# A decoder block of two attentions and a ternary feed-forward: the mask of the cross attention on GpSimd instead of VectorE, and new lists of steps for all engines

## The chip, the cores and the metric

One NeuronCore of a Trainium2 chip runs the whole kernel in one launch. The metric is the device time of one execution in microseconds; the median of the runs is given. The engines are called TensorE (PE; its weight loads PEld), VectorE (DVE), ScalarE (ACT), GpSimd (POOL) and SyncE (SP, which issues the loads and stores).

## What is computed

A decoder block on x (32 batches, 256 tokens, width 256, float32), post-norm, three parts:

```python
x = layernorm(x + self_attention(x))                 # 16 heads of 64, 4 key/value heads, rope, alibi bias, softmax over 256
x = layernorm(x + cross_attention(q=x, k=v=ctx, cell))
x = layernorm(x + ffn(x))                            # bitlinear: activations to 8 bits, ternary weights, silu(gate) * up, 1024 wide

# in cross_attention: 16 heads of 16, layernorm ahead of each of four projections, windows of 64 queries
mask = (i >= j) & (j != -1)          # each window sees itself and the window before it
mask = mask & (req == rek)           # and only keys with the same cell number (0 to 63) as the query
p = jnp.where(mask, p, jnp.finfo(p.dtype).min)
a = jax.nn.softmax(p, axis=-1)
```

## The kernel before

The kernel is written by hand on five engines with semaphores. A batch is 256 tokens, two tiles of 128. Every piece of work of a batch is a step with a name and, for some, a number, and every engine has its part of the step under the same name: `(S, 4)` is on TensorE the scores of head pair 4, on VectorE the addition of the alibi bias and the row maxima (L1046), on ScalarE the four exps with their sums (L1372).

The names that matter here, in the order of a batch:

- Self attention: X (split of the input in high and low halves, for the float32 products are made as three matmuls of halves), K, V, `Q, t, 1` and `Q, t, 2` (projection and rope of half the heads for token tile t), kT and qT (transposes), S 0 to 7 (scores of a head pair), R 0 to 15 (VectorE takes the reciprocal of the sums, L1053, and GpSimd scales the probabilities, L1464), T 0 to 15 (transposes of the probabilities on TensorE, copied out of PSUM by ScalarE, L1379), O 0 to 3 (probabilities times values), W (output projection), YS and X1 (norm, on GpSimd L1475 to L1484).
- Cross attention: C, CS and KV (keys and values of ctx), NX (transposes of the normed input), QX, QXT, KXT, mask (VectorE, L1142 to L1148), SX 0 to 3 (scores of a window; VectorE adds the mask and takes maxima, L1158; ScalarE takes eight exps, L1396), TX, OX, BX, OS, NO, PO.
- Feed-forward: FS, X2, QN, XQ (the quantised input transposed), G and U 0 to 3 (gate and up; ScalarE takes the tanh of G, L1417, VectorE multiplies in the up half, L1255), HS 0 and 1 (scale of the hidden values; GpSimd's multiplication is L1526), HT (their transposes; VectorE's conversion is L1274), D (down projection), ZS and out.

The order of work is written out in three tables: HEAD (the start), BODY (one turn, 27 times), and TAIL (the end). For each engine BODY lists steps with a lag: `(3, "XQ")` in turn `it` is XQ of batch it - 3, so four to five batches are under way at a time. `order(engine)` puts the three together, and each engine runs its list from first to last. An engine that comes to a step waits for the semaphores named in that step's code: `at("KXT_mm", b)` for another engine's part, `freed(...)` for the PSUM bank, which is handed on from the step that used it before in TensorE's list. PSUM has eight banks: scores 0 and 1, T 2, K/V/Q/TX 3, kT/qT/O/W 4, G with SX 5, U with SX 6, all others 7.

A step `fill` in HEAD and TAIL multiplies a matrix of ones with an identity, n matmuls of 256 columns into a bank that nobody reads (L718).

The mask is two tables of 128x128 per batch. In VectorE's step it is made from `cellk` (the keys' cell numbers on every partition), `cellqf` (the query's number, one column a tile) and `pen` (1 where the window forbids the key): not equal, or `pen`, times -1e30.

## Time and profile before

| | |
|---|---|
| median of 3 runs | 2224.98 us (2223.38 to 2226.06) |
| profiled execution | 2226.64 us, its span 2224.7 us |
| granted TensorE clock, mean | 0.996 |
| TensorE busy | 2139.7 us (96%), 19659 matmuls |
| TensorE weight loads | 1665.7 us (75%) |
| VectorE busy | 1906.7 us (86%), 7884 instructions |
| ScalarE busy | 1699.2 us (76%), 4746 |
| GpSimd busy | 1420.7 us (64%), 1670 |
| DMA, queue of SP | 85104 packets, 70.93 MB, 11.8% of 16 engines |

A busy share is an average over the start, 27 equal turns and the end. The rows further down are times from the start of the span: a start, a duration, the engine, the line of the kernel, the operation with what it writes and reads, and in brackets the idle time ahead of it with what ended it.

### The profile page before, as it was taken

The page shows a single profiled execution, that of the slowest core. Times are in us where ns is not written, and L with a number is a line of the kernel's source. Part 1 is how long each engine was busy: PE and PEld are TensorE (multiplying, and loading weights), DVE is VectorE, ACT ScalarE, POOL GpSimd, SP SyncE. Part 2 cuts the span into 40 slices and gives each one's busy share as a digit, 9 for nine tenths or more (in the row PEclk, how much of TensorE's full clock was granted, in tenths as well). Part 3 has the DMA queues.
Part 4 walks back from the last instruction along what each step waited for, and adds up shares of the span by engine and source line. Part 5 has one row for each costly group of instructions (what it writes and reads, how often), then busy time and mean ns, then how long its engine had stood idle before and what let it go on. Part 6 is the DMA issues. An engine that isn't in the chain of part 4 may idle for free. (4 is left out here: it accounts for less than half of the span.)

```text
span 2224.7 us, 58431 instructions
## 1 busy us (share of the span) xinstructions
PE 2139.7 (96%) x19659; PEld 1665.7 (75%) x19722; DVE 1906.7 (86%) x7884; ACT 1699.2 (76%) x4746; POOL 1420.7 (64%) x1670
## 2 busy tenths in 40 slices
PE   7899999999999999999999999999999999999986
PEld 6677777777777777777777777777777777777764
DVE  5778888888988889988888898888988888889876
ACT  4687778887778887777888777888777788877752
POOL 2566666666766666776666676666677666667531
PEclk9999999999999999999999999999999999999999
DMA  4010101101110110110110111011011111011100
GB/s 165 11 35 25 37 25 35 27 25 37 37 36 24 28 37 26 37 37 25 35 28 25 37 37 34 26 28 37 26 37 37 25 35 28 25 37 37 27 21 11
DMA packets 85399, 74.68 MB, mean 34 GB/s; under 512 B 18544, under 2 KB 79344, under 8 KB 85104
## 3 DMA queue, kind: packets, MB, share of 16 engines
q1 hardware_dynamic: 85104, 70.93, 11.8%
q8 instruction: 163, 2.67, 0.5%
q14 instruction: 132, 1.08, 0.2%
HBM read 45.72 MB, written 8.39 MB: 24 GB/s over the span
## 5 line engine op out<-in xcount | busy, mean ns | idle before, releaser
L1464 POOL TENSOR_TENSOR prob<-prob,precs 128x512 f32<-128x512 f32 x512 | 528.5, 1040 | 551.3 <-DVE precs L1053 548.0
L1372 ACT ACTIVATE prob<-prob,nmax 128x256 f32<-128x256 f32 x1024 | 508.6, 504 | 46.0 <-DVE nmax L1046 46.0
L1046 DVE CUSTOM_DVE_ANT_0 prob<-bank,alibi 128x256 f32<-128x256 f32 x1024 | 371.5, 419 | 23.3 <-PE bank L760 23.2
L1379 ACT COPY pT<-bank 128x512 f32<-128x512 f32 x512 | 302.8, 591 | 57.0 <-PE bank L644 55.8
L644 PE MATMUL bank<-ident,prob 128*128 128x128 f32 x2048 | 316.0, 277 | 3.5 <-ACT pT L1379 3.0
L1396 ACT ACTIVATE px<-px,nmx 128x128 f32<-128x128 f32 x1024 | 313.7, 398 | 6.2 <-DVE nmx L1158 6.2
L644 PEld LDWEIGHTS bank<-ident,prob 128*128 128x128 f32 x2048 | 231.1, 141 | 55.5 <-issue 39.2
L779 PE MATMUL bank<-pT,v_sb 128*64 128x256 f32 x2048 | 250.4, 387 | 4.0 <-DVE qq_lo L1037 3.6
L1158 DVE CUSTOM_DVE_ANT_0 px<-bank,mask 128x128 f32<-128x128 f32 x1024 | 226.4, 287 | 3.7 <-issue 1.7
L779 PEld LDWEIGHTS bank<-pT,v_sb 128*64 128x64 f32 x2048 | 137.2, 137 | 101.2 <-issue 39.9
L1460 POOL TENSOR_TENSOR qtok<-qtok,by_sin 128x512 f32<-128x512 f32 x128 | 164.7, 1287 | 56.0 <-DVE by_sin L1027 46.1
L1372 ACT ACTIVATION_READ_ACCUMULATOR prob<-prob,nmax 128x1 f32 x1024 | 198.2, 194 | 0.0
L660 PE MATMUL bank<-w_hi,x_hi 128*128 128x256 f32 (+1 forms) x512 | 190.5, 372 | 4.0 <-POOL x_lo L1444 1.5
L1417 ACT ACTIVATE hh<-bank,ax 128x512 f32<-128x512 f32 x128 | 88.2, 689 | 133.2 <-PE bank L891 133.1
L1457 POOL TENSOR_TENSOR qtok<-qtok,rope 128x512 f32<-128x512 f32 x128 | 164.9, 1288 | 33.4 <-ACT qtok L1353 33.4
L660 PE MATMUL bank<-w_lo,x_hi 128*128 128x256 f32 (+1 forms) x512 | 173.2, 338 | 0.0
L660 PE MATMUL bank<-w_hi,x_lo 128*128 128x256 f32 (+1 forms) x512 | 172.8, 337 | 0.0
L760 PE MATMUL bank<-kk_hi,qq_hi 64*128 64x256 f32 x1024 | 170.6, 330 | 1.5 <-DVE kk_lo L1032 1.0
L644 PE MATMUL bank<-ident,px 128*128 128x128 f32 x1032 | 160.2, 278 | 7.3 <-ACT px L1396 2.9
L1403 ACT COPY pTx<-bank 128x512 f32<-128x512 f32 x252 | 146.5, 581 | 12.6 <-PE bank L644 12.5
L790 PE MATMUL bank<-wo_hi,oT_hi 128*128 128x256 f32 x512 | 146.2, 286 | 0.0
L760 PE MATMUL bank<-kk_hi,qq_lo 64*128 64x256 f32 x1024 | 144.2, 278 | 0.0
(223 smaller groups left out, 5950.0 us busy)
## 6 DMA issues: line engine op xcount, KB each, us to landing
raw<-in_xT SPq DMA_DIRECT2D x32, 256.0 KB, 3.0
xtok<-in_x SPq DMA_DIRECT2D x32, 256.0 KB, 2.9
kx_tok<-in_ctx SPq DMA_DIRECT2D x32, 256.0 KB, 3.0
raw<-in_ctxT SPq DMA_DIRECT2D x32, 256.0 KB, 3.0
kx<-k_sin SPq DMA_DIRECT2D x256, 32.0 KB, 2.0
vs<-vx SPq DMA_DIRECT2D x64, 128.0 KB, 2.3
out_y<-x SPq DMA_DIRECT2D x31, 256.0 KB, 3.2
cellk<-in_cell SPq DMA_DIRECT2D x32, 64.0 KB, 3.8
```

The source lines that it names most:

```text
L644: last = nc.tensor.transpose(bank[:, n * P:(n + 1) * P], src, ident[:])
L660: last = mm(to, xs[:, k, t * P:(t + 1) * P], ws[:, k, cols], start=i == 0, stop=i == KT * 3 - 1)
L760: last = mm(psum[SCORES[c]][:, q * L:(q + 1) * L], qs[half, u % 2, m, q * P:(q + 1) * P], ks[half, p // 4, :], start=i == 0, stop=i == 2)
L779: last = mm(psum[bank][c * HD:(c + 1) * HD, m * L:(m + 1) * L], v_sb[:, k, g * HD:(g + 1) * HD], pT[:, m, c, k, :], start=k == 0, stop=k = ...
L1046: v.tensor_tensor_reduce(out=prob[:, (2 * p + q) % SLOTS, c, :], in0=psum[SCORES[c]][:, q * L:(q + 1) * L], in1=alibi[:, p % 2, :], scale= ...
L1158: v.tensor_tensor_reduce(out=px[:, s % 2, i, :], in0=psum[xscores(b)[r]][:, h * P:(h + 1) * P], in1=mask[:, s % 2, :], scale=-1.0, scalar= ...
L1372: nc.scalar.activation(prob[:, (2 * p + q) % SLOTS, c, :], prob[:, (2 * p + q) % SLOTS, c, :], ACT.Exp, bias=nmax[:, i:i + 1], scale=-1.0, ...
L1379: nc.scalar.copy(pT[:, p % 2, :, :, q * P:(q + 1) * P].rearrange("p c k n -> p (c k) n"), bank[:].rearrange("p (c n) -> p c n", c=4)).then ...
L1396: ins = nc.scalar.activation(px[:, s % 2, i, :], px[:, s % 2, i, :], ACT.Exp, bias=nmx[:, 8 * s + i:8 * s + i + 1], scale=-1.0)
L1457: g.tensor_tensor(heads, heads, rope[:, 0, t:t + 1, :].to_broadcast([P, 8, HD]), ALU.mult).then_inc(sem["q_cos"], 1)
L1460: g.tensor_tensor(qtok[:, t, :], qtok[:, t, :], by_sin[:], ALU.add).then_inc(sem["rot_sum"], 1)
L1464: g.tensor_tensor(prob[:, n % SLOTS, :, :], prob[:, n % SLOTS, :, :], precs[:, 2 * n:2 * n + 2].unsqueeze(2).to_broadcast([P, 2, L]), ALU. ...
```

## The change

The mask leaves VectorE's lists and code and becomes a step of GpSimd. There the compare gives 1 for equal, times 1e30, and a table `pen` of -1e30 or -2e30 is added. GpSimd's step waits for the last maxima of SX of the batch before. VectorE's KV waits for OX of the batch before, and GpSimd's ZS for the output of the batch before:

```diff
@@ VectorE @@
                         if t == 0:
                             dve.wait_ge(*landed("kx_filled", b - 1))
+                            dve.wait_ge(*at("OX_mm", b - 1, 1))
                             dve.wait_ge(*at("c_rstd", b))
...
-                    elif kind == "mask":
-                        dve.wait_ge(*landed("cell_loaded", b))
-                        v.tensor_copy(cellqf[:], cellq[:]).then_inc(sem["cellq_ready"], 1)
-                        dve.wait_ge(*at("cellq_ready", b))
-                        for t in range(TT):
-                            v.scalar_tensor_tensor(out=mask[:, t, :], in0=cellk[:, t, :], scalar=cellqf[:, t:t + 1], in1=pen[:, t, :],
-                                                   op0=ALU.not_equal, op1=ALU.max).then_inc(sem["pen_ready"], 1)
-                        dve.wait_ge(*at("pen_ready", b, 1))
-                        v.tensor_scalar(mask[:], mask[:], -BIG, None, ALU.mult).then_inc(sem["mask_ready"], 1)
@@ GpSimd @@
+                    elif kind == "mask":
+                        pool.wait_ge(*landed("cell_loaded", b))
+                        g.tensor_copy(cellqf[:], cellq[:]).then_inc(sem["cellq_ready"], 1)
+                        if b == 0:
+                            pool.wait_ge(later_loaded[0], 16 * len(later_loads[0]))
+                        pool.wait_ge(*at("sx_neg", b - 1, 31))
+                        pool.wait_ge(*at("cellq_ready", b))
+                        for t in range(TT):
+                            g.tensor_scalar(mask[:, t, :], cellk[:, t, :], cellqf[:, t:t + 1], BIG, ALU.is_equal, ALU.mult)\
+                                .then_inc(sem["pen_ready"], 1)
+                        pool.wait_ge(*at("pen_ready", b, 1))
+                        g.tensor_tensor(mask[:], mask[:], pen[:], ALU.add).then_inc(sem["mask_ready"], 1)
...
+                        pool.wait_ge(*at("out_ready", b - 1))
                         pool.wait_ge(*at("z_eps", b))
@@ the table @@
-    return dict(rope=f(rope), alibi=f(alibi), q_scale=f(q_scale), ropex=f(np.concatenate(ropex, axis=1)), pen=f(np.concatenate([first, second], axis=1)))
+    return dict(rope=f(rope), alibi=f(alibi), q_scale=f(q_scale), ropex=f(np.concatenate(ropex, axis=1)), pen=f(-BIG * (1.0 + np.concatenate([first, second], axis=1))))
```

HEAD, BODY and TAIL of all five engines are in a new order. Of TensorE's lists the middle of BODY and both ends read:

```diff
@@ BODY, "pe" @@
-        (1, 'T', 1), (1, 'S', 2), (1, 'T', 2), (3, 'PO'), (2, 'W', 1), (2, 'KV', 0), (1, 'V'), (1, 'qT', 2), (1, 'T', 3),
-        (1, 'S', 3), (2, 'KV', 1), (1, 'O', 0), (1, 'T', 4), (2, 'NX'), (0, 'K'), (3, 'XQ'), (1, 'T', 5), (1, 'S', 4),
-        (3, 'G', 0), (3, 'U', 0), (2, 'QX'), (1, 'T', 6), (1, 'qT', 3), (3, 'G', 1), (3, 'U', 1), (0, 'Q', 0, 1),
-        (2, 'KXT'), (1, 'T', 7), (3, 'G', 2), (3, 'U', 2), (1, 'S', 5), (1, 'O', 1), (1, 'T', 8), (3, 'G', 3),
+        (1, 'T', 1), (1, 'S', 2), (1, 'T', 2), (3, 'PO'), (2, 'W', 1), (1, 'T', 3), (2, 'KV', 0), (1, 'S', 3),
+        (1, 'qT', 2), (1, 'V'), (2, 'KV', 1), (1, 'O', 0), (2, 'NX'), (1, 'T', 4), (0, 'K'), (3, 'XQ'), (1, 'T', 5),
+        (1, 'S', 4), (3, 'G', 0), (1, 'qT', 3), (3, 'U', 0), (2, 'QX'), (3, 'G', 1), (1, 'T', 6), (0, 'Q', 0, 1),
+        (3, 'U', 1), (1, 'T', 7), (2, 'KXT'), (3, 'G', 2), (1, 'O', 1), (3, 'U', 2), (1, 'T', 8), (1, 'S', 5),
@@ HEAD, "pe", its first steps @@
-        (0, 'fill', 0, 38), (0, 'first', 0), (0, 'first', 1), (0, 'K'), (0, 'fill', 0, 8), (0, 'Q', 0, 1), (0, 'first', 2), (0, 'prep', 1), (0, 'fill', 0, 26), (0, 'prep', 2),
+        (0, 'fill', 0, 5), (0, 'first', 0), (0, 'first', 1), (0, 'fill', 0, 38), (0, 'fill', 0, 9), (0, 'fill', 0, 8),
+        (0, 'K'), (0, 'fill', 0, 26), (0, 'first', 2), (0, 'Q', 0, 1), (0, 'prep', 1), (0, 'prep', 2), (0, 'Q', 1, 1),
...
+        (0, 'prep', 3), (0, 'V'), (0, 'qT', 0), (0, 'fill', 6, 10), (0, 'fill', 6, 4), (0, 'kT'), (0, 'S', 0),
+        (0, 'fill', 0, 8), (0, 'fill', 6, 26), (0, 'qT', 1), (0, 'fill', 6, 9), (0, 'fill', 0, 24), (0, 'S', 1),
@@ TAIL, "pe" and "dve", their last steps @@
-        (31, 'fill', 3, 8), (31, 'G', 3), (31, 'U', 3), (31, 'fill', 3, 16), (31, 'HT', 0), (31, 'fill', 3, 8), (31, 'D', 0),
-        (31, 'fill', 3, 8), (31, 'HT', 1), (31, 'fill', 5, 4), (31, 'D', 1),
+        (31, 'U', 2), (31, 'G', 2), (31, 'fill', 3, 8), (31, 'U', 3), (31, 'G', 3), (31, 'HT', 0), (31, 'D', 0),
+        (31, 'HT', 1), (31, 'D', 1), (31, 'fill', 3, 8), (31, 'fill', 3, 16), (31, 'fill', 5, 4),
...
-        (31, 'U', 0), (31, 'U', 1), (31, 'HS', 0), (31, 'U', 2), (31, 'U', 3), (31, 'HS', 1), (31, 'HT', 0),
-        (31, 'D', 0), (31, 'HT', 1), (31, 'D', 1), (31, 'ZS'), (31, 'out'),
+        (31, 'X2'), (31, 'QN'), (31, 'XQ'), (30, 'ZS'), (31, 'U', 0), (31, 'U', 1), (31, 'HS', 0), (31, 'U', 2),
+        (31, 'U', 3), (31, 'HT', 0), (31, 'HS', 1), (31, 'D', 0), (31, 'HT', 1), (31, 'D', 1), (31, 'ZS'),
```

On VectorE, QN stands behind KV 1 instead of between the two KV, and R 8 behind U 1 instead of behind U 0.

ScalarE in the middle of a turn, before: the tanh of G 0, the exps of S 4, the tanh of G 1, the copy of T 6, qT 3, the copy of Q 0 1 and that of T 7.

```order
L1417 ACTIVATE hh<-bank,ax 128x512
L1372 ACTIVATE prob,psums<-prob,nmax 128x256 x4
L1417 ACTIVATE hh<-bank,ax 128x512
L1379 COPY pT<-bank 128x4x128
L1364 ACTIVATE qq_hi<-bank,q_scale 128x512
L1353 COPY qtok<-bank 128x512
L1379 COPY pT<-bank 128x4x128
```

The same place now, from the tanh of G 0 to the copy of T 7:

```order
L1422 ACTIVATE hh<-bank,ax 128x512
L1384 COPY pT<-bank 128x4x128
L1369 ACTIVATE qq_hi<-bank,q_scale 128x512
L1422 ACTIVATE hh<-bank,ax 128x512
L1384 COPY pT<-bank 128x4x128
L1377 ACTIVATE prob,psums<-prob,nmax 128x256 x4
L1358 COPY qtok<-bank 128x512
L1384 COPY pT<-bank 128x4x128
```

The exps of S 4 moved from ahead of G 1's tanh to behind the copy of T 6; qT 3 moved ahead of G 1.

GpSimd in the same stretch, before: X1 (two rows), K's sum, R 8 and R 9, QX, `Q 0 1` (two rows), R 10 and the scaling of HS 0.

```order
L1481 TENSOR_SCALAR x<-xtok,y_negm,y_rstd 128x256 x2
L1484 TENSOR_TENSOR x<-x,brow 128x512
L1451 TENSOR_TENSOR ktok<-ktok,by_sin 128x512
L1464 TENSOR_TENSOR prob<-prob,precs 128x512 x2
L1487 TENSOR_TENSOR qx_tok<-qx_tok,q_sin 128x512
L1457 TENSOR_TENSOR qtok<-qtok,rope 128x512
L1460 TENSOR_TENSOR qtok<-qtok,by_sin 128x512
L1464 TENSOR_TENSOR prob<-prob,precs 128x512
L1526 TENSOR_SCALAR hh<-hh,hs 128x1024
```

The same stretch now:

```order
L1456 TENSOR_TENSOR ktok<-ktok,by_sin 128x512
L1469 TENSOR_TENSOR prob<-prob,precs 128x512
L1486 TENSOR_SCALAR x<-xtok,y_negm,y_rstd 128x256 x2
L1489 TENSOR_TENSOR x<-x,brow 128x512
L1469 TENSOR_TENSOR prob<-prob,precs 128x512
L1492 TENSOR_TENSOR qx_tok<-qx_tok,q_sin 128x512
L1498 CAST cellqf<-cellq 128x2
L1504 TENSOR_SCALAR mask<-cellk,cellqf 128x128 x2
L1507 TENSOR_TENSOR mask<-mask,pen 128x256
L1543 TENSOR_SCALAR hh<-hh,hs 128x1024
L1462 TENSOR_TENSOR qtok<-qtok,rope 128x512
L1465 TENSOR_TENSOR qtok<-qtok,by_sin 128x512
```

X1 moved between R 8 and R 9, the mask stands behind QX, and HS 0 ahead of `Q 0 1`.

## Rows read from the trace of the kernel before

**Rows 1.** Windows: length, busy PE, PEld, DVE, ACT, POOL; PEclk; DMA share, GB/s.

```profile
1000.00:1400.00 400.00, 394.29 (x3658) 307.45 (x3664) 353.48 (x1495) 320.66 (x902) 269.43 (x315) 1.00 0.12 31
```

**Rows 2.** Timeline of PE, XQ of one turn to XQ of the next.

```profile
978.11 0.38 PE L653 MATMUL bank<-ident,q_sin 128*128 128x128 bf16 x4
...
1040.92 0.65 PE L644 MATMUL bank<-ident,prob 128*128 128x128 f32 x4
1041.68 0.63 PE L644 MATMUL bank<-ident,xtok 128*128 128x128 f32 x4
1042.06 0.36 PE L660 MATMUL bank<-w_hi,x_hi 128*128 128x256 f32 x1
...
1043.45 0.28 PE L660 MATMUL bank<-w_lo,x_hi 128*128 128x256 f32 x1
1043.80 0.38 PE L653 MATMUL bank<-ident,q_sin 128*128 128x128 bf16 x4
```

**Rows 3.** The same timeline, from T 6 to KXT.

```profile
1047.82 0.60 PE L644 MATMUL bank<-ident,prob 128*128 128x128 f32 x4
1048.26 0.60 PE L644 MATMUL bank<-ident,qtok 128*128 128x128 f32 x4
...
1049.12 0.60 PE L901 MATMUL bank<-wu,xqT 128*128 128x512 bf16 x2
...
1050.94 0.60 PE L644 MATMUL bank<-ident,kx_tok 128*128 128x128 f32 x4
```

**Rows 4.** Windows: from ScalarE's exps of SX 0 to D 0.

```profile
1063.14:1077.67 14.53, 14.06 (x160) 9.73 (x159) 13.35 (x88) 14.21 (x45) 8.64 (x8) 1.00 0.00 1
```

**Rows 5.** Timeline of DVE, the mask's first and last instruction.

```profile
1016.82 0.17 DVE L1142 CAST cellqf<-cellq 128x2 f32<-128x2 int32 x1
...
1017.66 0.29 DVE L1148 TENSOR_SCALAR mask<-mask 128x256 f32<-128x256 f32 x1
```

**Rows 6.** Timeline of ACT: S 4, G 1, T 6, the exps of SX 0.

```profile
1046.83 0.50 ACT L1372 ACTIVATE prob<-prob,nmax 128x256 f32<-128x256 f32 x1
...
1049.33 0.69 ACT L1417 ACTIVATE hh<-bank,ax 128x512 f32<-128x512 f32 x1 [0.43 <-PE bank L891]
1049.91 0.58 ACT L1379 COPY pT<-bank 128x512 f32<-128x512 f32 x1
...
1063.14 2.44 ACT L1396 ACTIVATE px<-px,nmx 128x128 f32<-128x128 f32 x8
```

**Rows 7.** Timeline of POOL, X1, R 8 with R 9, and HS 0.

```profile
1047.18 1.09 POOL L1481 TENSOR_SCALAR x<-xtok,y_negm,y_rstd 128x256 f32<-128x256 f32 x2 [0.21 <-issue]
1048.36 1.28 POOL L1484 TENSOR_TENSOR x<-x,brow 128x512 f32<-128x512 f32 x1
...
1050.85 2.05 POOL L1464 TENSOR_TENSOR prob<-prob,precs 128x512 f32<-128x512 f32 x2
...
1061.90 1.12 POOL L1526 TENSOR_SCALAR hh<-hh,hs 128x1024 f32<-128x1024 f32 x1
```

**Rows 8.** Timeline of DVE, start: the last split ahead of K.

```profile
7.50 0.69 DVE L1001 TENSOR_TENSOR w_lo<-px,w_hi 128x512 fp32r<-128x512 f32 x1
```

**Rows 9.** Timeline of PE, start: fill, Q 0 1, prep 1, fill.

```profile
3.07 6.48 PE L718 MATMUL bank<-ones,ident 128*128 128x256 bf16 x38 [3.07 <-POOL ident L1549]
...
14.23 0.50 PE L660 MATMUL bank<-w_hi,x_hi 128*128 128x512 f32 x1 [0.59 <-DVE by_sin L1017]
...
17.73 3.69 PE L680 MATMUL bank<-pTx,hh 128*128 128x256 f32 x16 [1.84 <-issue]
21.26 3.00 PE L718 MATMUL bank<-ones,ident 128*128 128x256 bf16 x26
```

**Rows 10.** Timeline of DVE, end: HT 0 and D 1.

```profile
2211.80 0.69 DVE L1274 TENSOR_SCALAR hqT<-bank 128x1024 bf16<-128x1024 int16 x1
...
2218.43 0.48 DVE L1280 SCALAR_TENSOR_TENSOR px<-bank,hs,px 128x256 f32<-128x256 f32 x1 [1.14 <-PE bank L914]
```

**Rows 11.** Timeline of PE, end: HT 1.

```profile
2215.93 0.62 PE L653 MATMUL bank<-ident,hh 128*128 128x128 bf16 x8
```

40 lines of the change are left out of this document (22 added, 18 removed), and 378 rows, old and new, of tables (BODY, HEAD, TAIL).

## Prediction

> **What bounds the kernel now.** I read the windows first, then one turn of the loop on TensorE's timeline, then ScalarE, GpSimd and VectorE over the same turn, and last the two ends of the program. In the 400 us from 1000 to 1400 TensorE is busy for 394.29 at a granted clock of 1.00 (2.4 GHz), VectorE for 353.48, ScalarE for 320.66 and GpSimd for 269.43 [rows 1]: TensorE is the bound, and little of it can be had back. The same step, XQ, begins at 978.11 and at 1043.80 [rows 2], so one turn (one batch) takes 65.69 us, and there are 27 turns. Within a turn the reader is to look for steps that begin later than the step before them allows. The transposes of T4 begin at 1040.92 and those of NX at 1041.68, 0.76 apart [rows 2], where four transposes otherwise take 0.44 (T6 from 1047.82 to the next step at 1048.26 [rows 3]): a wait of 0.33. The last matmul of K begins at 1043.45 and XQ 0.35 later [rows 2], where a matmul of K takes 0.12 (the twelve go from 1042.06 to 1043.45): a wait of 0.23. The others found in a turn are as small, and together these waits are some 1.3 us; 27 times that, 36 us, is the most that a better order alone can gain inside the loop.
>
> TensorE is not the bound everywhere. From the first exp of SX0 (1063.14) to the start of D0 (1077.67) ScalarE is busy for 14.21 of 14.53 us [rows 4]. The change leaves the same work in that stretch of ScalarE's list, so if SX0's exps begin later, counted from XQ, the turn becomes longer by the same amount.
>
> All times below are laid out against XQ at 1043.80, as if the turn before had been equal.
>
> **NX and XQ (gain).** NX stands ahead of T4 on TensorE now, and QN, on which XQ depends, stands behind both halves of KV on VectorE, while one turn's mask is gone from there. I take the 0.33 at NX whole, and 0.15 of the 0.23 at XQ, since K still stands right ahead of it: **-0.48 us per turn**; at least nothing, at most all 1.3.
>
> **Mask off VectorE (nothing).** The cast begins at 1016.82, and the last of its four instructions at 1017.66 takes 0.29 [rows 5]: 1.1 us. At that place TensorE goes on without a wait for VectorE, so TensorE's own work covers the mask, and taking it away is worth nothing by itself. It could be worth something only where VectorE is late, and those places are the two above.
>
> **ScalarE: S4's exps behind G1 (cost A).** Before, the exps of S4 ran from 1046.83 to 1048.90 (the tanh of G1 at 1049.33 less the 0.43 of idle time ahead of it), 2.07 us [rows 6], between the tanh of G0 and that of G1, while TensorE did QX. Now they stand behind the copy of T6, and TensorE reaches T6 only after G1. From G1's matmuls on, ScalarE needs: 0.21 of handoff (1049.12, where the step behind G1 begins [rows 3], to 1049.33 [rows 6]), 0.58 for the tanh (to 1049.91), 0.5 for the copy of T6 (0.58, of which the next instruction overlaps a little), 2.07 for the exps, 0.5 for the copy of Q01, 0.58 for that of T7, and 0.21 until TensorE has it: 4.65 us. O1 on TensorE needs T7's copy, and now has fewer steps ahead of it: T6 0.44, Q01 and U1 1.82 together (1049.12 to 1050.94 [rows 3]), T7, KXT and G2 0.44 each, 3.6 us. So O1 waits some **1.0 us** that it did not wait before; of this the small waits behind it may take back 0.3.
>
> **GpSimd: the mask in the way of Q01 (cost B).** With qT3 moved ahead, QX ends and G1 begins 0.43 later than 1047.82 (where T6 began behind QX [rows 3]), at 1048.2, and G1 ends at 1048.6. S4's sums, which R8 divides by, come 0.21 + 0.58 + 0.5 + 2.07 behind that, at 1051.95, and U1, which stands ahead of R8 on VectorE, is done by then too. So GpSimd's R8 begins at 1052.0; before, R8 and R9 went as one pair from 1050.85 [rows 7]. Then follow in GpSimd's list R8 1.03 (half of that pair's 2.05), X1 2.45 (1.18 from 1047.18 to 1048.36 and the 1.28 there, less a little overlap [rows 7]), R9 1.03, QX 1.25 (the same operation on the same shape), the mask, HS0 1.10 (1.12 at 1061.90 [rows 7]) and the product and the sum of Q01, 1.25 each. With a mask of 1.8 us Q01 is done at 1063.1. VectorE's next rotated product (Q11) waits for that, because there is one buffer for it, and takes 0.6 (an estimate: 0.69 for a 128x512 product of VectorE [rows 8], less the overlap); SX0's first tile behind it 0.3: ScalarE's exps of SX0 begin at 1064.1 against 1063.14 [rows 6], **+0.95 us**. A and B lie on the same stretch, so the later decides, and they are not added.
>
> **What the mask takes on GpSimd.** The trace has no compare of 128x128 with a column on that engine. Nearest are the instructions on whole tiles: two of 128x256 with two column operands in 1.09, so 0.55 each, and one of 128x512 from two tiles in 1.28 [rows 7]. Halved for the size, two compares cost 0.3 each and the addition of the second table 0.66; the cast with the gaps of three dependent instructions I put at 0.55: 1.8 us. Below, I take it for no cheaper than the 1.1 that VectorE needs for its four instructions [rows 5]; above, compares at the price of 128x256 (0.55 each) give 2.4. I take 1.8, nearest to the rows of the same engine.
> By rows, then, GpSimd takes 1.8 us where VectorE takes 1.1, 1.6 times as long; for two whole inputs of 128x512 it takes 1.28 [rows 7] against 0.69 [rows 8]. The Trainium skill ("GPSIMD Engine Reference", Engine selection) says that elementwise work belongs on VectorE, as GpSimd is about 2 times slower for operations of two inputs and about equal for one. With the whole mask at that factor, an estimate by that page, it takes 2.2 us, SX0's exps come 0.4 later, and the time is 11 us higher, 2253; the rows of two inputs agree with the page (1.9 times), those of a compare are not in this trace.
>
> **Turns.** +1.0 (A and B alike) - 0.48 = **+0.5 us per turn** (with a mask of 1.1 A alone is left, less the 0.3 that the waits behind it may take: +0.2; with 2.4 it is 0.95 + 0.6 - 0.48 = +1.07): 27 x 0.5 = **+13.5 us**.
>
> **The start (+7).** Before, 38 junk matmuls ran while the first weights were loaded and split, and K began behind them. Now 55 of them (38, 9, 8) stand behind the wait for the split, whose last piece ends at 8.2 (7.50 + 0.69 [rows 8]). At 0.115 each (26 in 3.00 [rows 9]) they end at 14.5; at 0.17 (38 in 6.48, the first of the program) at 17.6. K takes 1.4, and 26 more 3.0, so Q01 begins at 18.9 to 22 against 14.23 [rows 9]. What follows it there waited for something else until 17.73, so 2.8 to 5.9 us of it remain. Between S0 and S1 stand 67 junk matmuls where there were 10, 57 x 0.115 = 6.6 us, which other engines' lateness may cover. Bounds +2.8 and +12.5; I take +7.
>
> **The end (-3).** The last HT0's result was quantised on VectorE only at 2211.80 [rows 10], behind HS1's reduction and scaling; now HT0 comes first and HS1's scaling behind it, so HT1's transposes, at 2215.93 before [rows 11], can begin near 2212.7 (0.69 for the quantising and 0.2 of handoff behind 2211.80), and the junk matmuls that lay between D0, HT1 and D1 are behind D1. The last D1 on VectorE (2218.43 [rows 10]) comes about 3 us sooner; bounds 0 and -5.
>
> New waits of KV on OX's end in the batch before, and of ZS on the output of the batch before, are met tens of microseconds ahead; the loads moved in SP's list use 12% of the DMA engines [rows 1]. Both at nothing.
>
> **Sum.** 2226.64 (the profiled execution) + 13.5 + 7 - 3 = 2244.1. The median of the runs stands 1.66 below the profiled one, so **2242.5 us**.
>
> **Rivals.**
> *Faster: the new waits are covered and the old ones go.* It decides at GpSimd's R8: if that begins by 1051.0 instead of 1052.0, and the mask costs no more than 1.8, SX0's exps are no later than before. For it: TensorE's turn has so few waits that what it loses at O1 it may take from the waits behind O1 (0.3 ahead of SX2 and D0 each). Then -0.48 x 27 = -13, with +4 at the ends: 2216; with all 1.3 gone 2194. Against it: the sums of S4 are the last instructions ahead of R8, and their place in the list is fixed.
> *Same: gains and costs cancel*, the mask hides in GpSimd's free time (130 of 400 us [rows 1]), R8 comes half as late, and 0.5 stands against 0.48; with the ends at +4 or less 2225 to 2229.
> *Slower still: the mask costs 2.4 or more on GpSimd.* 27 x 1.07 = 29, and 4 at the ends: 2258.
>
> **How the numbers follow.** The forecast 0.46, faster 0.28, same 0.12, the dearer mask 0.14. 0.2% is 4.4 us, about what a measurement of this kernel can tell from no change. So faster 0.28, same 0.12, slower 0.60. The forecast's own range is 2230 to 2257 (turn +0.2 to +0.75, start +2.8 to +12.5, not all at one end). With the faster case and most of the dearer mask the range is 2211 to 2263.
>
> **What would show it.** In the profile after: ScalarE's exps of SX0 20.3 us behind XQ where they were 19.34 behind (1043.80 to 1063.14); TensorE's O1 with a wait of 0.5 us or more for ScalarE's copy; no wait between T4 and K; GpSimd's mask near 1.8 us; XQ to XQ 66.2 us; Q01 in the start near 19. It is wrong if XQ to XQ is below 65.7, which would say that O1's wait or the mask was covered; if GpSimd's mask takes under 1.1 or above 2.4; or if the loop is as forecast and the ends moved by more than 12 us.

## The result, and the profile after

The changed kernel takes **2276.01 us** in the median (2274.21 to 2278.28) against 2225.52 for the kernel before: 1.0227 times as long, interval 1.0215 to 1.0239. It is slower, as forecast, but by 50 us where 17 were forecast.

| | before | after |
|---|---|---|
| profiled execution, its span | 2226.64, 2224.7 | 2276.24, 2274.5 |
| VectorE busy | 1906.7 us x7884 | 1881.6 us x7756 |
| GpSimd busy | 1420.7 us x1670 | 1496.7 us x1798 |
| ScalarE busy | 1699.2 us | 1700.5 us |
| first XQ (the start) | 186.09 | 202.86 |
| third XQ behind the first | 134.95 | 133.67 |
| 26 turns from there (a turn) | 1709.69 (65.76) | 1750.96 (67.34) |
| from XQ of batch 28 to the end | 193.97 | 187.01 |

The four last lines come from the begins of XQ on TensorE's timeline. They say where the 49.8 us of the spans are: +16.8 in the start, -1.3 in its two first turns, **+41.3 in the turns**, -7.0 in the end. VectorE has lost 25 us of work and GpSimd has got 76, at 128 instructions more.

One turn, TensorE's timeline of the changed kernel (columns as in [rows 2]):

```profile
1010.32 0.38 PE L666 MATMUL bank<-ident,q_sin 128*128 128x128 bf16 x4
...
1019.52 1.95 PE L792 MATMUL bank<-pT,v_sb 128*64 128x256 f32 x16 [0.60 <-ACT pT L1384]
...
1033.00 0.66 PE L657 MATMUL bank<-ident,px 128*128 128x128 f32 x4 [0.59 <-ACT px L1401]
...
1075.19 0.66 PE L657 MATMUL bank<-ident,xtok 128*128 128x128 f32 x4
1075.68 0.60 PE L657 MATMUL bank<-ident,prob 128*128 128x128 f32 x4
...
1077.43 0.28 PE L673 MATMUL bank<-w_lo,x_hi 128*128 128x256 f32 x1
1077.64 0.38 PE L666 MATMUL bank<-ident,q_sin 128*128 128x128 bf16 x4
```

XQ to XQ is 67.32. NX (1075.19) and T4 (1075.68) follow each other without the wait of [rows 2], and XQ begins 0.21 behind the begin of K's last matmul, where it was 0.35. O1 (1019.52) waits 0.60 us for a copy of ScalarE, and the first transposes of SX0's probabilities (TX, 1033.00) wait for ScalarE's exps. GpSimd in the same turn:

```profile
1018.57 1.04 POOL L1469 TENSOR_TENSOR prob<-prob,precs 128x512 f32<-128x512 f32 x1 [2.15 <-DVE precs L1066]
...
1023.01 1.28 POOL L1492 TENSOR_TENSOR qx_tok<-qx_tok,q_sin 128x512 f32<-128x512 f32 x1
1024.23 0.18 POOL L1498 CAST cellqf<-cellq 128x2 f32<-128x2 int32 x1
1024.60 1.55 POOL L1504 TENSOR_SCALAR mask<-cellk,cellqf 128x128 f32<-128x128 int32 x2 [0.18 <-POOL cellqf L1498]
1026.23 0.74 POOL L1507 TENSOR_TENSOR mask<-mask,pen 128x256 f32<-128x256 f32 x1
1026.94 1.12 POOL L1543 TENSOR_SCALAR hh<-hh,hs 128x1024 f32<-128x1024 f32 x1
...
1029.40 1.30 POOL L1465 TENSOR_TENSOR qtok<-qtok,by_sin 128x512 f32<-128x512 f32 x1
```

R8 begins 8.25 behind XQ (the forecast's 1052.0 less 1043.80 is 8.2), and GpSimd has waited 2.15 us for it, with X1 next in its list. From the cast at 1024.23 to HS0 at 1026.94 the mask takes **2.71 us**; its two compares 1.55 of that. Behind it, VectorE and ScalarE:

```profile
1030.73 0.69 DVE L1040 TENSOR_TENSOR by_sin<-bank,rope 128x512 f32<-128x512 f32 x1 [1.27 <-POOL qtok L1465]
```

```profile
1031.66 2.45 ACT L1401 ACTIVATE px<-px,nmx 128x128 f32<-128x128 f32 x8 [1.15 <-DVE nmx L1163]
```

VectorE waits 1.27 us for the sum of Q01, ScalarE 1.15 us for VectorE, and SX0's exps begin 21.34 behind XQ, where they stood 19.34 behind [rows 2, 6]. From there to D0 ScalarE is as full as in [rows 4]; the windows of the changed kernel:

```profile
1000.00:1400.00 400.00, 387.47 (x3578) 296.32 (x3589) 341.17 (x1427) 312.62 (x878) 276.15 (x331) 1.00 0.12 31
1031.66:1046.12 14.46, 13.37 (x148) 8.57 (x149) 13.12 (x86) 14.23 (x43) 8.61 (x9) 1.00 0.02 4
```

So the 2.0 us are not caught up. Less the 0.46 won at NX (0.32) and XQ (0.14) they make 1.54, and the turn is 1.59 longer. The start on TensorE (with [rows 9]):

```profile
9.79 8.99 PE L731 MATMUL bank<-ones,ident 128*128 128x256 bf16 x55 [5.47 <-DVE w_lo L1014]
18.54 0.36 PE L673 MATMUL bank<-w_hi,x_hi 128*128 128x256 f32 x1
...
22.83 0.48 PE L673 MATMUL bank<-w_hi,x_hi 128*128 128x512 f32 x1
...
24.30 3.62 PE L693 MATMUL bank<-pTx,hh 128*128 128x256 f32 x16
31.48 5.41 PE L700 MATMUL bank<-pTx,ones 128*128 128x256 f32 x16 [3.56 <-DVE brow L951]
...
53.55 5.35 PE L731 MATMUL bank<-ones,ident 128*128 128x256 bf16 x34 [1.73 <-DVE nmax L1059]
58.73 0.60 PE L657 MATMUL bank<-ident,qtok 128*128 128x128 f32 x4
59.17 3.77 PE L731 MATMUL bank<-ones,ident 128*128 128x256 bf16 x33
```

K begins at 18.54, Q01 at 22.83, prep 1 at 24.30, and between S0 and S1 junk matmuls run for 9 us. The same matmuls of prep 2 (31.48 above) in the kernel before:

```profile
24.98 3.72 PE L687 MATMUL bank<-pTx,ones 128*128 128x256 f32 x16 [0.72 <-DVE brow L938]
```

By stages, prep 1 begins 6.6 us later than before, S0 10.1 (50.17 against 40.12), S1 20.1 (62.87 against 42.81) and the first XQ 16.8. Prep 2 is slow because TensorE's clock is: the 26 junk matmuls that stood between prep 1 and prep 2 are now ahead of Q01, TensorE is idle for 3.56 us, and the granted clock is 0.50 (1.2 GHz) from 32.7 to 36.1. It is 0.50 again from 46.4 to 56.5 and from 70.3 to 77.0, some 20 us in all ahead of the first XQ; in the kernel before it is 0.50 there only from 69.0 to 72.3.

### The profile page after: what moved, and what is told of

Same layout as the page of the kernel before. It is cut to its first block and busy times, and to the rows that moved or that the text cites. A ratio compares the mean times of both kernels' runs of the same rounds, so it can differ in the third digit from the quotient of the medians.

```text
span 2274.5 us, 58527 instructions
## 1 busy us (share of the span) xinstructions
PE 2154.2 (95%) x19659; PEld 1651.6 (73%) x19722; DVE 1881.6 (83%) x7756; ACT 1700.5 (75%) x4746; POOL 1496.7 (66%) x1798
## 5 line engine op out<-in xcount | busy, mean ns | idle before, releaser
L657 PE MATMUL bank<-ident,px 128*128 128x128 f32 x1032 | 162.0, 280 | 20.5 <-ACT px L1401 16.8
L657 PEld LDWEIGHTS bank<-ident,px 128*128 128x128 f32 x1032 | 112.6, 141 | 74.5 <-ACT px L1401 51.0
L1369 ACT ACTIVATE qq_hi<-bank,q_scale 128x512 fp32r<-128x512 f32 x128 | 89.1, 696 | 84.1 <-PE bank L657 84.1
```

Source lines behind the costliest of these rows:

```text
L657: last = nc.tensor.transpose(bank[:, n * P:(n + 1) * P], src, ident[:])
```

## The experiments

The theory after the result: the turn's loss is the mask on GpSimd's way to Q01 (cost B of the forecast at its true price), the start's loss the junk matmuls. Rivals, with the runs that test them: O1's wait, C's place (C is the rounding of ctx on ScalarE), the stretch behind G2, and the other steps of GpSimd's list. Each run is compared with runs of the kernel before on the same chip.

**The mask elsewhere on GpSimd.** One step moves:

```diff
-        (1, 'R', 9), (2, 'QX'), (2, 'mask'),
+        (1, 'R', 9), (2, 'QX'),
...
-(2, 'R', 15), (1, 'R', 0), (1, 'R', 1), (1, 'R', 2),
+(2, 'R', 15), (1, 'R', 0), (2, 'mask'), (1, 'R', 1), (1, 'R', 2),
```

> The changed kernel, with one step moved: in the turns, GpSimd makes the mask behind R 0 of the next batch, where it stood idle for 3.4 us, instead of behind QX. Theory (the mask of 2.74 us delays Q 0 1 on GpSimd, that delays VectorE's one buffer, SX 0 and the turn): ScalarE's exps of SX 0 begin 20.1 us behind XQ instead of 21.34, as ScalarE's own exps of S 6 end there; the turn falls from 67.3 to about 66.1 us, the time by 27 x 1.24 = 33 us to about 2243 us. Rival (ScalarE's S 4 behind G 1, with O 1's wait, sets the turn by itself): turn and time stay at 67.3 and 2276 us.

Measured: 2243.8 us, 1.0073 times before (1.0058 to 1.0088). XQ and the exps of SX0 in that run, TensorE and ScalarE:

```profile
932.59 0.38 PE L666 MATMUL bank<-ident,q_sin 128*128 128x128 bf16 x4
...
998.79 0.38 PE L666 MATMUL bank<-ident,q_sin 128*128 128x128 bf16 x4
```

```profile
952.74 2.45 ACT L1401 ACTIVATE px<-px,nmx 128x128 f32<-128x128 f32 x8
```

SX0 stands 20.15 behind XQ here (20.09 in the mean of the turns); 26 turns take 1720.10 (66.16 each) instead of 1750.96. With the rest of the list as it is, the mask's place is worth 1.19 us a turn, 31 of the 41 us.

**The mask back on VectorE.** GpSimd's step is gone, and VectorE's code of the kernel before is back, in VectorE's turn as follows:

```diff
-(1, 'kT'), (4, 'HT', 1), (2, 'R', 15), (1, 'S', 0), (4, 'D', 1),
+(1, 'kT'), (4, 'HT', 1), (2, 'R', 15), (1, 'S', 0), (2, 'mask'), (4, 'D', 1),
```

> The changed kernel with the mask back on VectorE, made as in the kernel before, behind S 0 of the next batch; the new order of all else stays. Theory (only the place on GpSimd's path to Q 0 1 matters): as with the mask moved on GpSimd, about 66.1 us a turn and 2243 us, within 7 us. Rival (VectorE is short of time, and every us of mask on it costs a us): 27 x 1.1 = 30 us more than with the mask moved, about 2273 us.

Measured: 2251.97 us, 1.0111 times before (1.0096 to 1.0126). Its 26 turns take 1720.28 us, the same as with the mask moved on GpSimd. It is 8 us more in the medians and 5.5 between the two profiled executions; of these 4.2 lie in the two turns ahead of the 26 (138.2 against 134.0), where the first masks stand behind K on VectorE (that this makes them was not tried), and 1.2 in the end. For the turn it is indifferent which of the two engines makes the mask there.

**The mask alone.** The kernel before, and of the change only the mask's code on GpSimd and its place:

```diff
-        (0, 'K'), (1, 'R', 8), (1, 'R', 9), (2, 'QX'), (0, 'Q', 0, 1), (1, 'R', 10), (3, 'HS', 0), (0, 'Q', 1, 1),
+        (0, 'K'), (1, 'R', 8), (1, 'R', 9), (2, 'QX'), (2, 'mask'), (0, 'Q', 0, 1), (1, 'R', 10), (3, 'HS', 0), (0, 'Q', 1, 1),
```

> The kernel before in its own order, with GpSimd making the mask behind QX as in the changed kernel, and nothing on VectorE. Theory (the cost is where the mask stands in the chain, and here HS 0 is not ahead of Q 0 1, GpSimd waits 1.6 us for VectorE inside Q 0 1 and 2.6 us behind it): the mask's 2.7 us are covered, the turn stays at 65.7 us and the time within 5 us of 2225. Rival (a mask on GpSimd at this place costs what it takes, whatever the order): 27 x 2 = 54 us more, about 2279 us. Second rival (VectorE's 1.1 us a turn are worth having): 27 x 1.1 = 30 us less, about 2196 us.

Measured: 2511.3 us, 1.1274 times before (1.1257 to 1.1291). None of the three had it. The waits of 400 us of its turns, of ScalarE (first) and of SyncE's queue (second):

```profile
ACT c_hi L1328 <- DMA raw<-in_ctxT: 50.9, 5, 10.5
```

```profile
SPq L611 <- POOL mask L1490: 146.5, 5, 29.3
```

L611 is the load of the cells. It stands first in SyncE's turn and waits until the mask of the batch before has read its cells. Made at QX, some 10 us behind XQ, that is 37 us later than on VectorE (the cast at 1016.82 [rows 5], 27 us ahead of XQ); SyncE's queue stands there for 29 us a turn, and the load of ctx stands behind it, so that ScalarE waits 10 us a turn for ctx. Behind such waits TensorE is slower too: the granted clock over 1000 to 1400 is 0.94, where the kernel before has 1.00 [rows 1]. The same with one move in SyncE's turn:

```diff
-        (2, 'load_cell'), (3, 'load_vs'), (2, 'load_ctxT'), (3, 'fill_kx'), (2, 'load_xtok'), (2, 'load_ctx'),
+        (3, 'load_vs'), (2, 'load_ctxT'), (3, 'fill_kx'), (2, 'load_xtok'), (2, 'load_ctx'), (2, 'load_cell'),
```

> The kernel before with GpSimd's mask behind QX as in the run that took 2511 us, and in SyncE's turns the load of the cells behind the load of ctx instead of at the head of the list. Theory (the 285 us were SyncE's list: the load of the next cells waits for the mask, now made some 30 us later in a turn, and the loads behind it for that): they go, the mask's 2.7 us on GpSimd are covered in this order, and the time is 2227 us within 7. Rival (GpSimd's place at QX costs by itself, as in the changed kernel): 27 x 2 = 54 us more than before, about 2280 us; second rival (another wait than SyncE's): near 2511 us.

Measured: 2240.29 us, 1.007 times before (1.0055 to 1.0085). All but 16 of the 285 us are gone, so they were SyncE's list. The 26 turns take 1710.2 us against 1709.69, so the mask at QX costs nothing in this order, and VectorE's 1.1 us a turn bring nothing. The 16 us are in the start (4) and in the end (11), whose lists I hadn't fitted to the mask; that this is the reason was not tried, and of the 4, 3 are within what one profile can tell (the run with the new end below, its start unchanged, has its first XQ at 189.28, against 186.09). GpSimd in a turn of it:

```profile
994.42 1.55 POOL L1490 TENSOR_SCALAR mask<-cellk,cellqf 128x128 f32<-128x128 int32 x2 [0.18 <-POOL cellqf L1484]
...
998.11 1.29 POOL L1451 TENSOR_TENSOR qtok<-qtok,by_sin 128x512 f32<-128x512 f32 x1
1000.87 1.04 POOL L1455 TENSOR_TENSOR prob<-prob,precs 128x512 f32<-128x512 f32 x1 [1.47 <-DVE precs L1053]
```

The mask takes the 1.6 us in which GpSimd waited for VectorE inside Q01 in the kernel before, and 1.1 of the 2.6 behind it; 1.47 are left. In the changed order the free time lies ahead of R8, and no step stands there in the list to use it.

**The start.** The fill steps of the head go back where they were, all else stays; the first of them:

```diff
-(0, 'fill', 0, 5), (0, 'first', 0), (0, 'first', 1), (0, 'fill', 0, 38), (0, 'fill', 0, 9), (0, 'fill', 0, 8),
-(0, 'K'), (0, 'fill', 0, 26), (0, 'first', 2), (0, 'Q', 0, 1), (0, 'prep', 1), (0, 'prep', 2), (0, 'Q', 1, 1),
+(0, 'fill', 0, 38), (0, 'first', 0), (0, 'first', 1), (0, 'K'), (0, 'fill', 0, 8), (0, 'first', 2), (0, 'Q', 0, 1),
+(0, 'prep', 1), (0, 'fill', 0, 26), (0, 'prep', 2), (0, 'Q', 1, 1),
...
-(0, 'fill', 0, 8), (0, 'fill', 6, 26), (0, 'qT', 1), (0, 'fill', 6, 9), (0, 'fill', 0, 24), (0, 'S', 1),
+(0, 'fill', 6, 10), (0, 'qT', 1), (0, 'S', 1),
```

> The changed kernel with the junk matmuls of the start put back where they stood in the kernel before; all other steps in the new order. Theory (the 55 ahead of K and the 67 between S 0 and S 1 stand on the path): K begins near 11 us instead of 18.5, prep 1 some 6 us sooner, and another 5 us come back at S 1: the first XQ 11 us sooner than 202.9, the time about 2265 us; the turns stay at 67.3 us. Rival (the start waits for loads and ScalarE's sums anyway): first XQ within 3 us of 202.9 and 2276 us.

Measured: 2264.89 us, 1.0165 times before (1.0148 to 1.0182); the first XQ at 189.01, 13.9 sooner; the turns unchanged (1751.43). Its end, the same lists, is 3.6 us longer than that of the changed kernel (190.6 against 187.0): between the XQ of batch 28 and the last XQ its granted clock is 0.50 for some 10 us, the changed kernel's never. In its start the clock is 1.00 up to 56 us, so the run puts back two things at once, the place of the junk matmuls on the path and the clock; how much of the 13.9 each makes is not shown. TensorE in its start, K and prep 1:

```profile
12.42 0.35 PE L673 MATMUL bank<-w_hi,x_hi 128*128 128x256 f32 x1 [2.47 <-POOL x_lo L1449]
...
19.42 3.72 PE L693 MATMUL bank<-pTx,hh 128*128 128x256 f32 x16 [2.18 <-DMA brow<-in_b_o]
```

**What is left of the turn: S4.** With the mask moved, on ScalarE:

```diff
-(3, 'G', 0), (1, 'T', 5), (1, 'qT', 3), (3, 'G', 1), (1, 'T', 6), (1, 'S', 4), (0, 'Q', 0, 1),
+(3, 'G', 0), (1, 'T', 5), (1, 'qT', 3), (1, 'S', 4), (3, 'G', 1), (1, 'T', 6), (0, 'Q', 0, 1),
```

> The changed kernel with the mask moved behind R 0 on GpSimd, and on ScalarE in the turns the exps of S 4 ahead of G 1's tanh again (behind qT 3). Theory (what is left of the loss per turn is S 4's place on ScalarE: O 1 waits 0.75 us for T 7's copy, and SX 0's exps stand 20.15 behind XQ where they were 19.35): O 1's wait goes, SX 0 comes near 19.4, the turn falls from 66.14 to about 65.4 us, and the time by 27 x 0.75 = 20 us from 2243.8 to about 2224 us. Rival (ScalarE's total of work in that stretch sets SX 0, wherever S 4 stands): turn 66.1 and 2244 us.

Measured: 2245.65 us, 1.0091 times before (1.0074 to 1.0108), so no gain over 2243.8, as its rival has it. TensorE's XQ and O1, and ScalarE's C and the exps of SX0, in that run:

```profile
932.28 0.38 PE L666 MATMUL bank<-ident,q_sin 128*128 128x128 bf16 x4
...
941.36 1.95 PE L792 MATMUL bank<-pT,v_sb 128*64 128x256 f32 x16 [0.20 <-DVE qq_lo L1050]
```

```profile
949.90 0.63 ACT L1342 CAST c_hi<-raw 128x512 fp32r<-128x512 f32 x1
...
952.46 2.44 ACT L1401 ACTIVATE px<-px,nmx 128x128 f32<-128x128 f32 x8
```

O1's wait for the copy is gone, yet SX0 still stands 20.18 behind XQ, and the turn is 66.2. So O1's wait (cost A) was not what SX0 waited for here.

**Mask, S4 and start together.** The edits of the three runs above, and in the head of VectorE:

```diff
-(0, 'wo_split'), (0, 'qT', 0), (0, 'kT'), (0, 'S', 0), (0, 'S', 1), (0, 'qT', 1),
+(0, 'qT', 0), (0, 'kT'), (0, 'S', 0), (0, 'S', 1), (0, 'wo_split'), (0, 'qT', 1),
```

> The same as the run with mask and S 4 moved, and in the start the junk matmuls and VectorE's split of wo put back where they stood before. Theory (the parts add): 11 us less from the junk matmuls and 2 from the split, about 2211 us, under the kernel before by 0.6%. Rival (the parts overlap, what is won in the start is lost to the first turns): about 2224 us, no better than the kernel before.

Measured: 2230.2 us, 1.0024 times before (1.0015 to 1.0034). The parts add as far as the start goes (first XQ at 186.37, as before), but S4 gave nothing, and it stays just above the kernel before: neither the theory nor its rival. VectorE's split of wo was worth 2.0 us between prep 1 and S0 (22.44 us, where the run with the junk matmuls alone has 24.46 and the kernel before 22.39).

**C on ScalarE**, on top of that:

```diff
-(1, 'O', 1), (3, 'G', 3), (1, 'S', 5), (0, 'Q', 1, 1), (1, 'T', 9), (1, 'C'), (1, 'S', 6),
+(1, 'O', 1), (1, 'C'), (3, 'G', 3), (1, 'S', 5), (0, 'Q', 1, 1), (1, 'T', 9), (1, 'S', 6),
```

> The run with mask, S 4 and the start put right, and on ScalarE in the turns C (the rounding of ctx, 0.63 us) ahead of the tanh of G 3, where ScalarE stands idle for 0.9 us, instead of ahead of the exps of S 6. Theory (what is left, SX 0 at 20.18 behind XQ, is C on ScalarE's full stretch from G 3 to SX 0, and behind it VectorE, whose first tile of SX 0 is ready at 19.97): SX 0 begins near 20.0, the turn falls by 0.2 to 66.0 us, the time by 5 us from 2230 to about 2225. Rival (ScalarE alone sets it): SX 0 at 19.6, the turn at 65.6 and 2214 us. Second rival (neither): 66.2 and 2230 us.

Measured: 2230.85 us, 1.0021 times before (1.0012 to 1.003). SX0 stands 20.07 behind XQ in the median turn, where it stood at 20.08 without the move, and the turn did not change (66.19). The second rival holds: neither.

**The stretch from G2 to S6 put back** on three engines, on top of that; TensorE, VectorE, ScalarE:

```diff
-(3, 'G', 2), (1, 'O', 1), (3, 'U', 2), (1, 'T', 8), (1, 'S', 5), (1, 'T', 9), (3, 'G', 3), (2, 'QXT'), (3, 'U', 3), (0, 'Q', 1, 1), (1, 'S', 6),
+(3, 'G', 2), (3, 'U', 2), (1, 'S', 5), (1, 'O', 1), (1, 'T', 8), (3, 'G', 3), (3, 'U', 3), (2, 'QXT'), (0, 'Q', 1, 1), (1, 'T', 9), (1, 'S', 6),
...
-(1, 'S', 5), (2, 'QXT'), (3, 'U', 3), (1, 'O', 1), (1, 'S', 6), (1, 'R', 10),
+(1, 'S', 5), (3, 'U', 3), (2, 'QXT'), (1, 'O', 1), (1, 'R', 10), (1, 'S', 6),
...
-(1, 'T', 7), (3, 'G', 2), (1, 'T', 8), (1, 'O', 1), (1, 'C'), (3, 'G', 3), (1, 'S', 5), (0, 'Q', 1, 1), (1, 'T', 9), (1, 'S', 6),
+(1, 'T', 7), (1, 'C'), (3, 'G', 2), (3, 'G', 3), (1, 'O', 1), (1, 'T', 8), (1, 'S', 5), (0, 'Q', 1, 1), (1, 'T', 9), (1, 'S', 6),
```

> The run with mask, S 4 and start put right, and in the turns the stretch from G 2 (TensorE), S 5 (VectorE) and T 7 (ScalarE) to S 6 in the order of the kernel before on these three engines; all else as changed. Theory (the 0.8 us by which SX 0 is still late are the small waits that the new order has in this stretch, of VectorE for TensorE ahead of QXT and S 6 and of ScalarE for G 3): SX 0 comes near 19.4 behind XQ, and as the gain of 0.4 at NX and XQ stays, the turn falls to 65.3 to 65.4 us; 26 x 0.8 = 21 us less than 2230, about 2209 us, the fastest of all. Rival (the lateness comes from ahead of this stretch, VectorE's HS 0 is 0.3 later there already): SX 0 at 19.9 or later, the turn at 66.0 or more, about 2226 us.

Measured: 2230.12 us, 1.0031 times before (1.0019 to 1.0043), SX0 at 20.19, the turn 66.22: the rival. So the rest lies ahead of that stretch. GpSimd and TensorE in that run (XQ at 916.20):

```profile
921.03 1.29 POOL L1456 TENSOR_TENSOR ktok<-ktok,by_sin 128x512 f32<-128x512 f32 x1
924.57 1.04 POOL L1469 TENSOR_TENSOR prob<-prob,precs 128x512 f32<-128x512 f32 x1 [2.25 <-DVE precs L1066]
925.60 1.10 POOL L1486 TENSOR_SCALAR x<-xtok,y_negm,y_rstd 128x256 f32<-128x256 f32 x2
...
929.02 1.28 POOL L1492 TENSOR_TENSOR qx_tok<-qx_tok,q_sin 128x512 f32<-128x512 f32 x1
```

```profile
930.35 0.66 PE L657 MATMUL bank<-ident,qx_tok 128*128 128x128 f32 x4 [0.60 <-POOL qx_tok L1492]
```

GpSimd waits 2.25 us for R8's sums, X1 (2.4 us) stands behind R8, and QX behind X1 comes 12.82 behind XQ; TensorE waits for it at QXT. In the kernel before X1 stands ahead of R8 [rows 7].

**X1 ahead of R8.** One move in GpSimd's turn, on top of the run with the stretch, on the run of mask, S4 and start, and on the changed kernel alone:

```diff
-(0, 'K'), (1, 'R', 8), (2, 'X1'),
+(0, 'K'), (2, 'X1'), (1, 'R', 8),
```

> On top of the run with the stretch put back, on GpSimd X1 goes ahead of R8, where the kernel before has it. Theory: the rest of the turn's loss is GpSimd's idle ahead of R8 (2.25 us, waiting for VectorE's sums) with X1 behind it; that makes QX late and TensorE wait 0.60 us for it at QXT. X1 fits into that idle, QX begins 10.5 behind XQ (was 12.8), the wait at QXT is gone, SX0 stands 19.2 to 19.6 behind XQ, a turn takes 65.3 to 65.6, 2206 to 2216 us. Rival: with that wait gone another one, of S6 on VectorE or of ScalarE's copies, ends at the same place: SX0 at 19.9 or more, a turn 66.0 or more, 2226 to 2232 us.

> The same move without the stretch put back (on the run with mask, S4 and start together). Theory that QX alone is the rest: the same 2206 to 2216 us, turn 65.3 to 65.6. Rival, that QX and the order of the stretch from G2 to S6 are both needed: a turn between 65.7 and 66.2, 2217 to 2231 us.

> The changed kernel with this one move alone; the mask stays ahead of HS0 and Q01. Theory: mask, HS0 and Q01 all begin some 2.3 us sooner, as the idle in which GpSimd waited for R8 is used; VectorE's wait for Q01's sum (1.27) is gone, SX0 stands 19.5 to 20.2 behind XQ, a turn 65.4 to 66.2, 26 turns 1700 to 1721, 2225 to 2246 us. Rival, that the mask ahead of Q01 costs its 1.2 us a turn wherever X1 stands: a turn 66.8 or more, 2262 us or more.

Measured: with the stretch **2214.83 us, 0.9956 times before (0.9943 to 0.9968)**, the fastest of all; SX0 19.63 behind XQ, the turn 65.62, 0.14 shorter than before. Without the stretch 2221.49, 0.9987 (0.9979 to 0.9996), the turn 65.88: its rival, both are needed. The changed kernel with this one move: 2242.45, 1.0083 (1.007 to 1.0097), SX0 20.09, the turn 66.09 instead of 67.34. TensorE's QXT in the first, and GpSimd in the last (XQ at 930.05):

```profile
924.55 0.60 PE L657 MATMUL bank<-ident,qx_tok 128*128 128x128 f32 x4
```

```profile
938.58 2.05 POOL L1469 TENSOR_TENSOR prob<-prob,precs 128x512 f32<-128x512 f32 x2
940.58 1.29 POOL L1492 TENSOR_TENSOR qx_tok<-qx_tok,q_sin 128x512 f32<-128x512 f32 x1
...
946.99 1.28 POOL L1465 TENSOR_TENSOR qtok<-qtok,by_sin 128x512 f32<-128x512 f32 x1
```

R8 and R9 are a pair again, QX begins 10.53 behind XQ (12.69 in the changed kernel), and Q01 is done 18.22 behind it (20.38), with the mask still in front of it. One step's place gives back 32.5 of the 41.3 us.

**The gain term by itself.** The kernel before with two moves, in TensorE's and in VectorE's turn:

```diff
-(1, 'O', 0), (1, 'T', 4), (2, 'NX'), (0, 'K')
+(1, 'O', 0), (2, 'NX'), (1, 'T', 4), (0, 'K')
...
-(2, 'KV', 0), (1, 'R', 4), (3, 'QN'), (1, 'qT', 2), (1, 'R', 5), (1, 'S', 3), (2, 'KV', 1),
+(2, 'KV', 0), (1, 'R', 4), (1, 'qT', 2), (1, 'R', 5), (1, 'S', 3), (2, 'KV', 1), (3, 'QN'),
```

> The kernel before with two moves in its turns alone: on TensorE NX ahead of T 4, on VectorE QN behind KV 1 instead of between the KV. The mask stays on VectorE. Theory (the forecast's gain term): the waits at NX and XQ go, 0.48 us a turn, 27 x 0.48 = 13 us less, about 2212 us; the turn is 65.25 us. Rival (the wait goes on to XQ, which waits for QN): turn and time unchanged, 65.72 and 2225 us.

Measured: 2351.93 us, 1.0565 times before (1.0551 to 1.058): a miss to the other side, for the theory and the rival. TensorE's wait in 400 us of its turns:

```profile
PE bank L660 <- POOL x_lo L1444: 19.4, 6, 3.2
```

In GpSimd's list QN stands ahead of R5 and of X, and K needs X's low half. VectorE's QN made later holds GpSimd there, and TensorE waits 3.2 us at K. The turn grows by more, 4.67 us (70.43), for behind the wait the clock falls: in one turn TensorE is idle for 3.24 us up to 1030.99, and the granted clock is 0.50 from 1032.4 to 1035.7. Over the 26 turns some 114 us pass at 0.50, over those of the kernel before none; at half speed that is up to 57 of the 122 us lost there (an estimate from these numbers). In the changed kernel GpSimd has R5 and X ahead of QN, so the gain is there, but only with the list of the third engine.

**The price of a compare.** Three runs of the kernel with the mask moved, each with three more instructions ahead of the compares:

```diff
+g.tensor_scalar(scr[:, 0, :], pen[:, 0, :], cellqf[:, 0:1], BIG, ALU.is_equal, ALU.mult)
+g.tensor_scalar(scr[:, 1, :], cellk[:, 1, :], cellqf[:, 0:1], 2.0, ALU.subtract, ALU.mult)
+g.tensor_scalar(scr[:, 2, :], pen[:, 1, :], cellqf[:, 0:1], 2.0, ALU.subtract, ALU.mult)
...
+g.tensor_scalar(scr[:, 0, :], pen[:, 0, :], cellqf[:, 0:1], cellqf[:, 1:2], ALU.is_equal, ALU.mult)
+g.tensor_scalar(scr[:, 1, :], pen[:, 0, :], cellqf[:, 0:1], None, ALU.is_equal)
+g.tensor_scalar(scr[:, 2, :], pen[:, 1, :], 2.0, 3.0, ALU.mult, ALU.add)
...
+g.tensor_scalar(scr[:, 0, :], pen[:, 0, :], cellqf[:, 0:1], 2.0, ALU.add, ALU.mult)
+g.tensor_scalar(scr[:, 1, :], pen[:, 0, :], cellqf[:, 0:1], cellqf[:, 1:2], ALU.add, ALU.mult)
+g.tensor_scalar(scr[:, 2:4, :], pen[:], cellqf[:, 0:1], 2.0, ALU.is_equal, ALU.mult)
```

> The changed kernel with the mask moved behind R 0, and ahead of the mask's compares three more instructions of GpSimd on 128x128 into a scratch tile that nobody reads: the same compare on a float32 tile, subtract and multiply on the int32 cells, and subtract and multiply on a float32 tile. Only their durations matter. By the forecast's price (half of a 128x256) each takes 0.28 us. Theory (the int32 operand is what costs): the two on float32 take about 0.3, the one on int32 0.78. Rival (the compare costs): the compare on float32 takes 0.78 and the other two 0.3. Second rival (128x128 with a column costs 0.78 whatever it is): all three 0.78.

> The changed kernel with the mask moved behind R 0, and ahead of the mask's compares three more instructions of GpSimd on 128x128 float32 into a scratch tile that nobody reads: compare and multiply with both operands from columns; the compare alone with one column; multiply and add with two constants. Only their durations matter. The forms measured so far, a column and a constant, took 0.72 to 0.74 whatever was read or computed. Theory (a column together with a constant costs the extra, since 128x256 with two columns takes 0.55): 0.3 for two columns, 0.3 for the compare alone and for two constants. Rival (each instruction on a 128x128 tile costs 0.7 on GpSimd): all three 0.7.

> The changed kernel with the mask moved behind R 0, and ahead of the mask's compares three more instructions of GpSimd on float32 into a scratch tile that nobody reads: add and multiply on 128x128 with a column and a constant; the same with two columns; compare and multiply on 128x256 with a column and a constant. Only their durations matter. Theory (add and multiply go faster on GpSimd than a compare or a subtraction): 0.3 us for the first two, 1.3 for the third. Rival (a column costs a fixed 0.4 a instruction, whatever the operation): 0.7, 0.8 and 0.9.

GpSimd's groups of instructions, 400 us of turns, of the three runs in that order (count, then busy us and mean ns of one):

```profile
L1504 POOL TENSOR_SCALAR scr<-pen,cellqf 128x128 f32<-128x128 f32 x6 | 4.5, 742 | 1.1 <-POOL cellqf L1499 1.1
L1505 POOL TENSOR_SCALAR scr<-cellk,cellqf 128x128 f32<-128x128 int32 x6 | 4.4, 726 | 0.4
L1506 POOL TENSOR_SCALAR scr<-pen,cellqf 128x128 f32<-128x128 f32 x6 | 4.3, 716 | 0.0
```

```profile
L1504 POOL TENSOR_SCALAR scr<-pen,cellqf 128x128 f32<-128x128 f32 x6 | 4.9, 814 | 1.1 <-POOL cellqf L1499 1.1
L1505 POOL TENSOR_SCALAR scr<-pen,cellqf 128x128 f32<-128x128 f32 x5 | 3.0, 608 | 0.0
L1506 POOL TENSOR_SCALAR scr<-pen 128x128 f32<-128x128 f32 x5 | 1.5, 298 | 0.0
```

```profile
L1506 POOL TENSOR_SCALAR scr<-pen,cellqf 128x256 f32<-128x256 f32 x5 | 5.8, 1170 | 0.0
L1505 POOL TENSOR_SCALAR scr<-pen,cellqf 128x128 f32<-128x128 f32 x5 | 2.2, 443 | 0.0
L1504 POOL TENSOR_SCALAR scr<-pen,cellqf 128x128 f32<-128x128 f32 x5 | 1.9, 373 | 0.9 <-POOL cellqf L1499 0.9
```

First run: compare and multiply on float32, subtract and multiply on int32 and on float32 all take 0.72 to 0.74, so it is not the int32 (the second rival). Second, where neither theory nor rival came out: compare and multiply with two columns 0.81, the compare alone 0.61, multiply and add with constants 0.30. Third: with add and multiply the same columns cost 0.37 (column and constant) and 0.44 (two columns), and the compare on 128x256 takes 1.17. The operation makes the most of the price, nearly as the theory of the third run has it. (One execution of each: 2313.4, 2291.78 and 2303.18 us. They are long because of the instructions added.)

**The end by itself.** The kernel before, its TAIL in the changed kernel's order on every engine (the mask stays on VectorE), and the two new waits of KV and ZS. On VectorE, at the very end:

```diff
-(31, 'U', 0), (31, 'U', 1), (31, 'HS', 0), (31, 'U', 2), (31, 'U', 3), (31, 'HS', 1), (31, 'HT', 0),
+(31, 'U', 0), (31, 'U', 1), (31, 'HS', 0), (31, 'U', 2), (31, 'U', 3), (31, 'HT', 0), (31, 'HS', 1),
```

> The kernel before, mask on VectorE, its start and turns as they were, and its end in the order that the changed kernel has there (with the two new waits of KV and ZS). Theory (the end's gain stands by itself: from the XQ of batch 28 to the end the changed kernel takes 187.0 us, the kernel before 194.0): 7 us less, about 2218 us, and so faster than both. Rival (the end's gain comes from what the slower turns had left finished ahead of it): 2225 us, unchanged.

Measured: **2219.96 us, 0.9964 times before (0.995 to 0.9978)**, faster than both kernels. The end's gain belongs to the end's lists (with the two waits) and can be had without the rest. Its size isn't one number: from the XQ of batch 28 to the end single profiles of the runs in the table below that have the new end take 184.5 (this run) to 190.6 us (the one with the junk matmuls put back).

| run | median us | to before | first XQ | 26 turns |
|---|---|---|---|---|
| after | 2276.01 | 1.0227 | 202.86 | 1750.96 |
| mask moved on GpSimd | 2243.8 | 1.0073 | 202.93 | 1720.10 |
| mask on VectorE | 2251.97 | 1.0111 | 202.83 | 1720.28 |
| fills as before | 2264.89 | 1.0165 | 189.01 | 1751.43 |
| mask moved, S4 | 2245.65 | 1.0091 | 202.61 | 1721.34 |
| mask moved, S4, fills | 2230.2 | 1.0024 | 186.37 | 1721.13 |
| the same, C moved, stretch back | 2230.12 | 1.0031 | 186.3 | 1721.69 |
| that and X1 ahead of R8 | 2214.83 | 0.9956 | 186.45 | 1706.02 |
| mask moved, S4, fills, X1 ahead of R8 | 2221.49 | 0.9987 | 185.56 | 1713.02 |
| after, X1 ahead of R8 | 2242.45 | 1.0083 | 201.22 | 1718.44 |
| before, mask on GpSimd | 2511.3 | 1.1274 | 189.38 | 1978.78 |
| before, mask on GpSimd, SyncE's list | 2240.29 | 1.007 | 190.11 | 1710.2 |
| before, NX and QN moved | 2351.93 | 1.0565 | 189.39 | 1831.26 |
| before, new end | 2219.96 | 0.9964 | 189.28 | 1711.24 |

## Why the prediction was right in its sign and too low

- **The mask's price failed.** "I take 1.8, nearest to the rows of the same engine", with 2.4 as the upper end: it took 2.71, beyond the 2.4 that the forecast named as a sign of being wrong. The step that failed is "Halved for the size, two compares cost 0.3 each": they took 1.55, and these 0.95 are the whole of the error. The row that was halved is an add and multiply with two columns; on 128x128 that takes 0.44, not half of 0.55, and a compare takes 0.74. (The upper end, by its own rows, is 0.55 + 0.55 + 0.66 + 0.55 = 2.3.) All else in cost B held: R8 8.25 behind XQ (8.2 forecast), SX0 at 21.34, near the forecast's 20.3 (1064.1 less 1043.80) and the 0.9 that the mask cost more. With 2.7 in the forecast's sum the turn would have been 0.95 + 0.9 - 0.48 = +1.37; it was +1.59.
 The Trainium skill ("GPSIMD Engine Reference", Engine selection) has GpSimd about 2 times slower for two inputs and roughly at line rate for one. The estimate by it, 2.2 us, erred to the same side. Measured, the mask is 2.4 times as long on GpSimd as on VectorE (2.71 against 1.13 [rows 5]), and the compares, which read one tile and a column, take 1.55 for two, more than the whole mask on VectorE, so for compares the trace doesn't agree.
- **Cost B was made of two things, and the forecast saw both.** It has R8 late and X1, of 2.45, between R8 and the mask; what it did not ask is whether X1 must stand there. The mask moved behind R0 gave 1.19 us a turn, X1 moved ahead of R8 gave 1.25, and they are the same loss: with X1 ahead, moving the mask as well (and S4) gives only 0.21 more (66.09 to 65.88). GpSimd had idle time for one of the two.
- **Cost A** was "some 1.0 us" and not added, since B was later. O1 waited 0.60, and S4 ahead gave nothing while QX was late. Whether it is a part of the 0.21 was not tried by itself.
- **The gain term** was right in its place and nearly in its size: the 0.32 at NX (0.33 in the forecast) is gone, and 0.14 of the wait at XQ (0.15 forecast). It shows in every run of the new order. In the mean turn SX0 stands later behind XQ than before by 2.01 us (changed kernel), 0.75 (mask moved), 0.76 (X1 ahead of R8 alone), 0.55 (mask, S4, start and X1) and 0.23 (with the stretch too), and the turn differs from before by +1.59, +0.40, +0.34, +0.13 and -0.14: each time SX0's lateness less 0.3 to 0.4. It is no property of the two moves, as the run with those alone showed.
- **Mask off VectorE, nothing:** shown. The kernel before keeps its turn (65.78 against 65.76) with the mask on GpSimd and SyncE's list put right.
- **The new waits and SyncE's list, "both at nothing":** right for the changed kernel, whose list has its loads elsewhere, but the view was too short: without the reordered list the same mask costs 285 us, a part of it by the lower clock.
- **The start** was sized at +7 with bounds +2.8 and +12.5, and measured +16.8 to the first XQ, +15.5 with the two turns behind it. Here two terms were too small and one was left out. K at 18.54 and Q01 at 22.83 are 0.9 and 0.8 behind the upper ends (17.6 and 22): the split of the weights ended at 9.68 instead of 8.2, and the 55 ran at 0.16 each, not 0.115; prep 1 came 6.6 later, where 2.8 to 5.9 were forecast. From S0 to S1 10.0 us were lost, where the forecast has 6.6 that "other engines' lateness may cover": 34 of the 67 ran at 0.157 each. Left out is the stretch from prep 1 to S0, 3.5 us: the forecast priced the junk matmuls where they stand now, and not the idle time and the low clock where they had stood; VectorE's split of wo makes 2.0 of it. The run with the fills put back gave 13.9 of the 16.8, the combined run, with the split of wo put back too, all.
- **The end** was sized at -3 and measured -7.0. Of that the last turn to the end, the part that the forecast spoke of, gives 2.1 (25.23 us behind the last XQ before, 23.13 after); the other 4.9 lie ahead of the last XQ, a stretch that the forecast did not look at. In it the kernel before has a granted clock of 0.50 twice, from 2154.5 to 2157.9 and from 2175.0 to 2178.4, and the changed kernel never; how much of the 4.9 that is stays open.

Set together: the turns +41.3 against +13.5, the start +15.5 against +7, the end -7.0 against -3. The forecast had the direction and the path (R8 late, the mask ahead of Q01, SX0, the turn) right and two sizes wrong, the compares and the start. The rival with the dearer mask, at 2258, had the right cause for the turns, stopped at 2.4 too, and had only 4 us at the ends.

## What to carry to other kernels

Price an operation by a row of the same operation, not only of the same engine and shape: on GpSimd a compare cost twice an add. When an engine waits ahead of a step, look at what stands behind that step and waits for nothing: here one move of that kind gave 1.25 us a turn, as much as taking the mask out of that place (1.19). When a step is moved, every queue that reads its signal moves too: the same mask cost 0.5 or 269 us over the 26 turns by where one load stood in SyncE's list. When work that only fills a wait is moved, price the wait that it leaves behind as well as the place where it goes.

## What the runs showed of the hardware that was not expected

On GpSimd, with 128x128 float32 and a column and a constant, add and multiply take 0.37 us, subtract and multiply 0.72, compare and multiply 0.74; a compare alone 0.61; multiply and add with constants 0.30. An int32 input in place of float32 made no difference (0.73 against 0.72). A compare on 128x256 takes 1.17, so most of it grows with the size.

A wait of TensorE can cost more than its length: in the run with NX and QN moved an idle stretch of 3.24 us a turn was followed by a granted clock of 0.50, and the turn grew by 4.67 us. In the start of the changed kernel the 16 matmuls of prep 2 took 5.41 us at that clock, in the kernel before 3.72.
